# An edge loop over half blocks: bias and maxima joined on TensorE, all tile sums added by VectorE, gathers counted by halves

## The chip, the cores and the metric

The kernel runs on one core of a Trainium2 chip. The metric is the device time of one execution in microseconds (us), less being better. TensorE (PE) multiplies matrices, VectorE (DVE) and ScalarE (ACT) work element by element, GpSimd (POOL) issues the gathers and SyncE (SP) most of the other transfers.

## The reference

One graph-attention layer with three layer norms. There are 6,250 nodes of 256 features, 8 heads of 32, and 106,250 edges that arrive sorted by destination.

```
score = einsum('ehd,ehd->eh', K[src], Q[dst]) / sqrt(HD) + edge_bias
m     = segment_max(score, dst);  ex = exp(score - m[dst])
out   = segment_sum(ex / segment_sum(ex, dst)[dst] * V[src], dst) @ Wp + bp
h1    = layer_norm(x + out);  h2 = layer_norm(h1 + gelu(h1 @ W1 + b1) @ W2 + b2)
return layernorm(x + h2)
```

## The kernel before

A first part (`tables_and_projections`) makes K and V, which go to memory, and Q, which stays on chip in three bf16 parts, and it makes index tables for the edges. The last parts merge cut sums and run the dense layers over 50 node tiles. Between them stands `edge_loop`, which the change rewrites.

The edges are cut into 880 steps of up to 128 edges, each within one node tile of 125 nodes, and 8 steps make a block, so there are 110 blocks. For each block the five engines run one `slot`, each its own program in its own order, tied together by semaphores. They work ahead: in the slot of block b the scores of b+1 are finished and those of b+2 begun.

What a block needs, in the order of the data:

- POOL (`gather`, line 592) issues eight indirect transfers of 128 rows of K and V into one of three buffers `kv`. It waits for `kv_free`, which DVE raises after the last `weigh` of the block that used the buffer. All eight count on one semaphore.
- PE (`hot_rows`, `hot_mod`) builds one-hot matrices in one PSUM bank, `hot_ps`; ACT (`hot`) turns each into `pick_t` or `sum_w`.
- PE (`pick_q`) takes the Q rows of each edge, two steps at a time; before each it loads two tile numbers into registers (`load_tiles`).
- DVE multiplies K with Q (`multiply`), adds up each head (`reduce`), scales and adds the bias (`finish_score`).
- PE turns the scores (`turn_score`), DVE scans for segment maxima (`scan_forward`, `scan_back`), PE turns those (`turn_max`), DVE subtracts (`subtract_max`), ACT takes the exponential.
- DVE multiplies V with the exponentials (`weigh`, two steps at a time), PE adds up the edges of a node (`sums`, one of four PSUM banks `o_ps` a step), and the result is added to `t_acc`: DVE adds steps 0 to 5 (`accumulate`); for steps 6 and 7 PE adds the old value in PSUM (`add_sums`) and ACT writes it back (`put_sums`).
- ACT copies the lanes of nodes that are cut between steps (`copy_cut`). PE may refill a bank of `o_ps` only after that copy.

## Time and profile before

| | us |
|---|---|
| median of 3 runs (1983.8 to 1992.58) | 1989.78 |
| the profiled execution | 1988.4 |
| its span, first to last instruction | 1986.7 |
| first `weigh` of the edge loop starts at | 164.18 |
| `weigh` of the last block starts at | 1460.53 |

The profiled execution is the only one with a trace. Its span is the time between its first and last instruction, and 1.7 us of its time lie outside. Starts of instructions are counted from the beginning of the span. An engine starts its next instruction before the one before has fully ended, so what an instruction costs its engine is read from start to start, not from its own length.

### The profile page before, as it was taken

What the parts mean: (1) busy time and instruction counts of PE and PEld (TensorE: products, weight loads), DVE (VectorE), ACT (ScalarE), POOL (GpSimd) and SP (SyncE); (2) the same over time, 40 slices, a digit from 0 to 9 for tenths busy, and PEclk for the clock granted to TensorE, in tenths of its full rate; (3) what the DMA queues carried; (4) which work ended last, traced back from release to release, by engine and by line L of the source; (5) the groups of instructions that cost most, each with busy time, mean ns of one, the idle gap of its engine ahead of it and who ended that gap; (6) DMA issues with size and microseconds to landing.
All of it is one profiled execution on the core that took longest, in us unless ns stands there. A gap on an engine that the chain in (4) does not pass through costs nothing. (4 is left out here: it accounts for less than half of the span.)

```text
span 1986.7 us, 48901 instructions
## 1 busy us (share of the span) xinstructions
PE 1770.8 (89%) x10178; PEld 1222.2 (62%) x10178; DVE 1654.1 (83%) x3685; ACT 1066.8 (54%) x2579; POOL 1129.8 (57%) x1249
## 2 busy tenths in 40 slices
PE   7968999998999999999999999999954799999997
PEld 5854555555555555555555555555532799999997
DVE  5577998988998898898998989888856688888886
ACT  5554555555555555555555555555541455555554
POOL 3045666666666666666666666666612455555553
PEclk9988999999999999999999999999985799999999
DMA  8626676666766766666666666666645111111110
GB/s 264 228 65 166 187 190 182 186 184 177 189 187 176 190 183 177 185 188 188 183 186 183 184 191 179 183 187 183 183 129 159 51 47 46 44 45 46 46 47 24
DMA packets 159388, 299.04 MB, mean 151 GB/s; under 512 B 54809, under 2 KB 91534, under 8 KB 159357
## 3 DMA queue, kind: packets, MB, share of 16 engines
q0 software_dynamic: 71792, 238.49, 43.5%
q1 hardware_dynamic: 84997, 57.92, 10.2%
q10 hardware_dynamic: 2568, 2.25, 0.4%
q8 instruction: 14, 0.23, 0.0%
q14 instruction: 17, 0.14, 0.0%
HBM read 266.96 MB, written 31.62 MB: 150 GB/s over the span
## 5 line engine op out<-in xcount | busy, mean ns | idle before, releaser
L600 POOL DMA_INDIRECT b_kv<-d_kv,b_idx x880 | 847.9, 964 | 466.9 <-issue 254.0
L773 PE MATMUL b_o_ps<-b_xw,b_sum_w 128*128 128x264 f32 x1760 | 513.2, 414 | 25.8 <-ACT b_lanes L886 20.5
L886 ACT ACTIVATE b_lanes<-b_o_ps 32x264 f32<-32x264 f32 x880 | 325.6, 381 | 320.7 <-DVE t_acc L1014 299.7
L726 PE MATMUL b_q_ps<-q_parts,b_pick_t 128*128 x2640 | 401.9, 283 | 54.6 <-issue 37.5
L726 PEld LDWEIGHTS b_q_ps<-q_parts,b_pick_t 128*128 128x128 bf16 x2640 | 256.1, 97 | 242.7 <-issue 168.6
L956 DVE TENSOR_TENSOR b_prod<-b_kv,b_q_ps 128x512 f32<-128x512 f32 x440 | 299.8, 681 | 125.1 <-DMA b_kv<-d_kv,b_idx 87.2
L773 PEld LDWEIGHTS b_o_ps<-b_xw,b_sum_w 128*128 128x128 f32 x1760 | 300.6, 191 | 136.7 <-issue 40.8
L1002 DVE TENSOR_TENSOR b_xw<-b_kv,b_prob 128x528 f32<-128x528 f32 x440 | 310.6, 706 | 1.4 <-PE b_o_ps L782 1.1
L962 DVE TENSOR_REDUCE b_score<-b_prod 128x16 f32<-128x512 f32 x440 | 298.8, 679 | 4.0
L1014 DVE TENSOR_TENSOR t_acc<-t_acc,b_o_ps 128x264 f32 x660 | 275.0, 417 | 9.4 <-DVE t_acc L1014 0.6
L860 ACT ACTIVATE b_pick_t<-b_hot_ps,b_one 128x512 bf16<-128x512 f32 x221 | 151.9, 687 | 135.6 <-PE b_hot_ps L744 113.8
L1557 PE MATMUL n_up_ps<-n_h_t,w_W 128*128 128x125 f32 x1600 | 192.8, 279 | 0.5 <-ACT n_h_t L1601 0.5
L1557 PEld LDWEIGHTS n_up_ps<-n_h_t,w_W 128*128 128x128 f32 x1600 | 184.2, 193 | 2.8 <-ACT n_h_t L1601 0.7
L1488 POOL TENSOR_TENSOR n_rstd<-n_mv,n_power 125x1 f32<-125x1 f32 x150 | 94.0, 636 | 143.1 <-DVE n_mv L1667 143.1
L860 ACT ACTIVATE b_sum_w<-b_hot_ps,b_one 128x512 f32<-128x512 f32 x220 | 150.7, 685 | 43.1 <-PE b_hot_ps L754 43.1
L1609 ACT ACTIVATE n_act_t<-n_up_ps,w_b 128x125 f32<-128x125 f32 x400 | 113.4, 367 | 98.7 <-PE n_up_ps L1557 98.7
L782 PE MATMUL b_o_ps<-t_acc,b_keep_t 128*128 x440 | 157.0, 439 | 3.1 <-ACT t_acc L891 1.3
L744 PE MATMUL b_hot_ps<-b_lanes,b_grid 5*128 5x512 bf16 x221 | 86.1, 390 | 44.0 <-issue 31.2
L891 ACT ACTIVATE t_acc<-b_o_ps 128x264 f32 x220 | 86.1, 391 | 36.7 <-PE b_o_ps L782 33.0
L1654 DVE TENSOR_TENSOR n_act_lo<-n_act_t,n_act_hi 128x500 fp32r<-128x500 f32 x100 | 88.0, 880 | 5.6 <-ACT n_act_hi L1612 5.2
L782 PEld LDWEIGHTS b_o_ps<-t_acc,b_keep_t 128*128 128x128 f32 x440 | 65.7, 188 | 41.5 <-issue 30.1
L754 PE MATMUL b_hot_ps<-b_grid,b_lanes 5*128 5x128 bf16 x880 | 86.6, 217 | 1.7 <-ACT b_pick_t L860 0.9
(213 smaller groups left out, 2077.1 us busy)
## 6 DMA issues: line engine op xcount, KB each, us to landing
b_kv<-d_kv,b_idx POOLq DMA_INDIRECT x880
d_kv<-a_kvst SPq DMA_DIRECT2D x48, 260.0 KB, 3.5
n_t_in<-d_t SPq DMA_DIRECT2D x50, 128.9 KB
n_x_in<-in_x SPq DMA_DIRECT2D x50, 125.0 KB
out<-n_res SPq DMA_DIRECT2D x50, 125.0 KB
d_t<-t_acc SPq DMA_DIRECT2D x1, 5775.0 KB
a_raw<-in_xT SPq DMA_DIRECT2D x9, 640.0 KB, 6.5
b_lanes<-d_nq SPq DMA_DIRECT2D x111, 32.2 KB
```

What stands on the lines that cost most here:

```text
L600: nc.gpsimd.indirect_dma_start(out=kv[:, q * BLK + j, :], out_offset=None, in_=dram["kv"], in_offset=bass.IndirectOffsetOnAxis(ap=idx[:, q ...
L726: last = nc.tensor.matmul(q_ps[pair % 2][:, j % 2, :], pick_t[:, q, j * P:(j + 1) * P], q_parts[:, bass.ds(tile[j % 2], 1), part * DIM:(pa ...
L773: last = nc.tensor.matmul(o_ps[j % 4][:, 0:XC], sum_w[:, j * P:(j + 1) * P], xw[:, j % 4, :], start=True, stop=j < BY_PE)
L782: nc.tensor.matmul(o_ps[j % 4][:, 0:XC], keep_t[:], t_acc[:, bass.ds(tile[j - BY_PE], 1), :], start=False, stop=True).then_inc(summed, 1)
L860: nc.scalar.activation(dst, hot_ps[:], ACT.Relu, scale=-1.0, bias=one[:]).then_inc(hot_used, 1)
L886: nc.scalar.activation(lanes[96:P, j, :], o_ps[j % 4][96:P, 0:XC], ACT.Copy).then_inc(cut_copied, 1)
L956: V.tensor_tensor(prod[:, pair % 2], kv[:, q * BLK + 2 * pair:q * BLK + 2 * pair + 2, 0:DIM], q_ps[pair % 2][:], ALU.mult).then_inc(prod_d ...
L962: V.tensor_reduce(score[:, q, 2 * H * pair:2 * H * (pair + 1)], prod[:, pair % 2].rearrange("p s (h d) -> p (s h) d", d=HD), axis=AX.X, op ...
L1002: ins = V.tensor_tensor(xw[:, j % 4:j % 4 + 2, :].rearrange("p s (h c) -> p s h c", c=HC), kv[:, q * BLK + j:q * BLK + j + 2, DIM:KVC].rea ...
L1014: V.tensor_tensor(at, at, o_ps[j % 4][:, 0:XC].unsqueeze(1), ALU.add).then_inc(acc_done, 1)
L1557: ins = nc.tensor.matmul(up_ps[half][:, m, 0:NT], w1[:, c, f * P:(f + 1) * P], h1_t[:, c, :], start=(c == 0), stop=(c == KC - 1))
L1609: ins = nc.scalar.activation(act_t[:, f, :], up_ps[half][:, m, 0:NT], ACT.Gelu, bias=b1[:, f:f + 1])
```

## The change

- Gathers go by halves of a block: each half (4 steps) waits for `x_ready` of the `weigh` that frees its part of the buffer, and has its own semaphore. `multiply` waits for the half that it reads.
- `weigh` and `reduce` handle 4 steps in one instruction.
- The bias is joined on PE: `turn_score` is two fp32 matmuls that add into one bank (scores turned, and bias spread over the heads). The factor 1/sqrt(HD) is put into Q in the first part. `differences` makes score plus bias minus maximum by three fp32 matmuls in one bank, which the exponential reads. `finish_score`, `turn_max` and `subtract_max` are gone.
- `add_sums` and `put_sums` are gone; DVE adds all eight steps.
- PE loads all eight tile numbers of a block by one load (`regs`) instead of five loads of two.
- The order of each slot is new. The first part no longer turns the bias table on PE and copies it on ACT; POOL stores it unturned. The first three blocks and the last two are written out ahead of and behind the loop.

```diff
+                for h in range(2):
+                    pool.wait_ge(x_ready, 2 * b + h + 1)
+                    pool.sem_inc(pool_go, 1)
+                    for j in range(HALF * h, HALF * h + HALF):
+                        nc.gpsimd.indirect_dma_start(
+                            out=kv[:, q * BLK + j, :], out_offset=None, in_=dram["kv"],
+                            in_offset=bass.IndirectOffsetOnAxis(ap=idx[:, q, j:j + 1], axis=0)).then_inc(gathered[q][h], 16)
+            slots(pool, gather)
...
-            def turn_score(b, q):
-                pe.wait_ge(score_ready, b + 1)
+            def turn_score(b, turn, q):
+                pe.wait_ge(bias_in[q], 16 * turn + 16)
                 pe.sem_inc(pe_go, 1)
-                nc.tensor.transpose(score_t, score[:, q, :], ident[:]).then_inc(score_turned, 1)
-            def hot_rows(b, turn, q, half, n):
+                pe.wait_ge(reduced, 2 * b + 2)
+                nc.tensor.matmul(score_t, score[:], ident[:], start=True, stop=False)
+                nc.tensor.matmul(score_t, spread, bias[q], start=False, stop=True).then_inc(score_turned, 1)
...
-            def turn_max(b):
+            def differences(b, q):
+                if not (isinstance(b, int) and b == 0):
+                    pe.wait_ge(prob_ready, b)
                 pe.wait_ge(max_ready, b + 1)
-                pe.sem_inc(pe_go, 1)
-                nc.tensor.transpose(max_e, seg_max, ident[0:L, 0:L]).then_inc(max_turned, 1)
-            def sums(b, j, more):
-                if j % 4 == 0:
-                    pe.wait_ge(hot_used, 4 * b + (6 + j // 2 if more else 5 + j // 4))
-                pe.wait_ge(x_ready, BLK // 2 * b + j // 2 + 1)
-                for j in (j, j + 1):
+                nc.tensor.matmul(diff, ident[:], score[:], start=True, stop=False)
+                nc.tensor.matmul(diff, bias[q], spread, start=False, stop=False)
+                nc.tensor.matmul(diff, seg_max, minus, start=False, stop=True).then_inc(diff_ready, 1)
+            def sums(b, j0, more):
+                if j0 % HALF == 0:
+                    h = j0 // HALF
+                    pe.wait_ge(hot_used, 6 + h if isinstance(b, int) and b == 0 else 4 * b + (5 + 2 * h if more else 4 + h))
+                    pe.wait_ge(x_ready, 2 * b + h + 1 + 6)
+                for j in (j0, j0 + 1):
                     pe.wait_ge(cut_copied, BLK * b + j + 1)
-                    last = nc.tensor.matmul(o_ps[j % 4][:, 0:XC], sum_w[:, j * P:(j + 1) * P], xw[:, j % 4, :],
-                                            start=True, stop=j < BY_PE)
-                    if j < BY_PE:
-                        last.then_inc(summed, 1)
-            def add_sums(b, tile, j):
-                pe.wait_ge(acc_done, BLK * b + j + 1)
-                nc.tensor.matmul(o_ps[j % 4][:, 0:XC], keep_t[:], t_acc[:, bass.ds(tile[j - BY_PE], 1), :],
-                                 start=False, stop=True).then_inc(summed, 1)
-            def slot(b, turn, q, more, more2, more3):
+                    nc.tensor.matmul(o_ps[j % 4][:, 0:XC], sum_w[:, j * P:(j + 1) * P], xw[:, j, :],
+                                     start=True, stop=True).then_inc(sum_made, 1)
...
+            def slot(b, turn, q, first, more, more2):
                 q1, q2 = (q + 1) % RING, (q + 2) % RING
-                t1, t2 = turn + 1 if q >= 2 else turn, turn + 1 if q >= 1 else turn
-                n = 4 * b + 7
-                tile0 = load_tiles(turn, q, BY_PE // 2)
-                if more3:
-                    hot_rows(b + 2, t2, q2, 1, n)
+                t1, t2 = (turn + 1 if q >= 2 else turn), (turn + 1 if q >= 1 else turn)
+                n = 4 * b + 6
+                if more2:
+                    hot_rows(t2, q2, 0, n)
+                    ahead = regs(tiles[0:1, q2, :], tiles_in[q2], t2)
                 sums(b, 0, more)
+                if more2:
+                    pick_q(b + 2, q2, 0, ahead[0:2])
+                sums(b, 2, more)
                 if more:
-                    pick_q(b + 1, q1, 3, load_tiles(t1, q1, 3))
-                sums(b, 2, more)
+                    turn_score(b + 1, t1, q1)
+                    hot_mod(t1, q1, 0, n + (1 if more2 else 0))
                 if more2:
-                    pick_q(b + 2, q2, 0, load_tiles(t2, q2, 0))
+                    pick_q(b + 2, q2, 1, ahead[2:4])
                 sums(b, 4, more)
-                if more:
-                    hot_mod(t1, q1, 0, n + (1 if more3 else 0))
-                    turn_score(b + 1, q1)
                 if more2:
-                    pick_q(b + 2, q2, 1, load_tiles(t2, q2, 1))
-                if more3:
-                    hot_rows(b + 3, turn + 1, q, 0, n + 2)
+                    hot_rows(t2, q2, 1, n + 2)
                 sums(b, 6, more)
                 if more:
-                    turn_max(b + 1)
-                    hot_mod(t1, q1, 1, n + (3 if more3 else 1))
-                add_sums(b, tile0, 6)
+                    differences(b + 1, q1)
+                    hot_mod(t1, q1, 1, n + (3 if more2 else 1))
                 if more2:
-                    pick_q(b + 2, q2, 2, load_tiles(t2, q2, 2))
-                add_sums(b, tile0, 7)
+                    pick_q(b + 2, q2, 2, ahead[4:6])
+                    pick_q(b + 2, q2, 3, ahead[6:8])
...
             def exponential(b):
+                if not (isinstance(b, int) and b == 0):
+                    act.wait_ge(x_ready, 2 * b + 6)
                 act.wait_ge(diff_ready, b + 1)
-                nc.scalar.activation(prob[:], diff[:], ACT.Exp).then_inc(prob_ready, 1)
+                nc.scalar.activation(prob[:], diff, ACT.Exp).then_inc(prob_ready, 1)
...
-            def slot(b, turn, q, more, more3):
-                n = 4 * b + 7
-                act.wait_ge(tiles_in[q], 16 * turn + 16)
-                act.sem_inc(act_go, 1)
-                tile = nc.values_load_multi_w_load_instructions(
-                    tiles[0:1, q, BY_PE:BLK], engines=[mybir.EngineType.Activation], min_val=0, max_val=T_TILES - 1,
-                    skip_runtime_bounds_check_because="a count of at most T_TILES - 1 comparisons")[1]
-                if more3:
-                    hot_rows((q + 2) % RING, 1, n)
+            def slot(b, turn, q, first, more, more2):
+                q2 = (q + 2) % RING
+                n = 4 * b + 6
+                if more2:
+                    hot_rows(q2, 0, n)
                 copy_cut(b, 0)
+                if more:
+                    hot_mod(0, n + (1 if more2 else 0))
                 copy_cut(b, 1)
                 copy_cut(b, 2)
+                if more2:
+                    hot_rows(q2, 1, n + 2)
+                copy_cut(b, 3)
                 if more:
-                    hot_mod(0, n + (1 if more3 else 0))
-                copy_cut(b, 3)
-                if more3:
-                    hot_rows(q, 0, n + 2)
-                copy_cut(b, 4)
-                copy_cut(b, 5)
-                if more:
+                    keep_max(b + 1)
                     exponential(b + 1)
-                    keep_max(b + 1)
-                put_sums(b, 6, tile)
-                if more:
-                    hot_mod(1, n + (3 if more3 else 1))
-                copy_cut(b, 6)
-                put_sums(b, 7, tile)
-                copy_cut(b, 7)
-            for n in range(5):
+                    hot_mod(1, n + (3 if more2 else 1))
+                for j in range(4, BLK):
+                    copy_cut(b, j)
...
                 dve.wait_ge(prob_ready, b + 1)
                 weigh(0)
                 if more:
-                    multiply(b + 1, q1, 2)
-                weigh(2)
+                    multiply(b + 1, t1, q1, 2)
+                    multiply(b + 1, t1, q1, 3)
                 dve.wait_ge(tiles_in[q], 16 * turn + 16)
                 dve.sem_inc(dve_go, 1)
                 tile = nc.values_load_multi_w_load_instructions(
-                    tiles[0:1, q, 0:BY_PE], engines=[DVE], min_val=0, max_val=T_TILES - 1,
+                    tiles[0:1, q, :], engines=[DVE], min_val=0, max_val=T_TILES - 1,
                     skip_runtime_bounds_check_because="a count of at most T_TILES - 1 comparisons")[1]
                 if more:
-                    reduce(b + 1, q1, 2)
+                    reduce(b + 1, 1)
                 accumulate(0)
-                if more:
-                    multiply(b + 1, q1, 3)
-                weigh(4)
+                weigh(1)
                 accumulate(1)
-                if more:
-                    reduce(b + 1, q1, 3)
                 accumulate(2)
                 if more:
-                    finish_score(b + 1, t1, q1)
+                    scan_forward(b + 1, t1, q1)
                 accumulate(3)
-                weigh(6)
-                accumulate(4)
-                dve.wait_ge(x_ready, BLK // 2 * b + BLK // 2)
-                dve.sem_inc(kv_free, 1)
-                if more:
-                    scan_forward(b + 1, t1, q1)
-                accumulate(5)
                 if more:
                     scan_back(b + 1, q1, True)
                 if more2:
-                    dve.wait_ge(gathered[q2], BLK * 16 * t2 + BLK * 16)
-                    multiply(b + 2, q2, 0)
-                if more:
-                    subtract_max(b + 1, q1)
+                    multiply(b + 2, t2, q2, 0)
+                accumulate(4)
                 if more2:
-                    reduce(b + 2, q2, 0)
-                    multiply(b + 2, q2, 1)
-                    reduce(b + 2, q2, 1)
-            dve.sem_inc(acc_done, 1)
-            dve.wait_ge(gathered[0], BLK * 16)
-            for pair in range(4):
-                multiply(0, 0, pair)
-                reduce(0, 0, pair)
-            finish_score(0, 0, 0)
+                    multiply(b + 2, t2, q2, 1)
+                for j in range(5, BLK):
+                    accumulate(j)
+                if more2:
+                    reduce(b + 2, 0)
```

Three places of the order on the engines, as the programs stand. First PE at the start of a slot. Before: `b_tiles` are the tile numbers, `b_hot_ps` the one-hot bank, `b_o_ps` the sums.

```order
L713 TENSOR_LOAD b_tiles [waits tiles_in0]
L743 ISA
L744 MATMUL b_hot_ps<-b_lanes,b_grid 128x512 [waits hot_used]
L768 REGISTER_ALU
L769 REGISTER_ALU [waits hot_used]
L772 ISA [waits x_ready]
L773 MATMUL b_o_ps<-b_xw,b_sum_w 128x264 [waits cut_copied]
```

And now, where the load takes eight numbers:

```order
L747 ISA [waits row_in2]
L748 MATMUL b_hot_ps<-b_lanes,b_grid 128x512 [waits hot_used]
L714 TENSOR_LOAD b_tiles [waits tiles_in2]
L778 REGISTER_ALU
L780 ISA [waits hot_used]
L783 ISA [waits x_ready]
L784 MATMUL b_o_ps<-b_xw,b_sum_w 128x264 [waits cut_copied]
```

The load moved from ahead of the one-hot matmul to between it and the first sums.

Second, ACT in the middle of a slot, where `b_lanes<-b_o_ps` is `copy_cut`, and `b_pick_t` and `b_sum_w` are one-hot results. Before, the copies of steps 2, 3 and 4 (the last row):

```order
L859 REGISTER_ALU
L860 ACTIVATE b_sum_w<-b_hot_ps,b_one 128x512 [waits hot_made]
L882 REGISTER_ALU
L886 ACTIVATE b_lanes<-b_o_ps 32x264 [waits acc_done]
L859 REGISTER_ALU
L860 ACTIVATE b_pick_t<-b_hot_ps,b_one 128x512 [waits hot_made]
L882 REGISTER_ALU
L886 ACTIVATE b_lanes<-b_o_ps 32x264 [waits cut_stored1,acc_done]
```

Now, from the copy of step 2 on:

```order
L878 ACTIVATE b_lanes<-b_o_ps 32x264 [waits acc_done]
L848 REGISTER_ALU
L849 ACTIVATE b_pick_t<-b_hot_ps,b_one 128x512 [waits hot_made]
L874 REGISTER_ALU
L878 ACTIVATE b_lanes<-b_o_ps 32x264 [waits acc_done]
L868 REGISTER_ALU
L869 ISA [waits max_ready]
L869 ACTIVATE b_lanes<-b_lanes 64x2
L862 ISA
L864 ACTIVATE b_prob<-b_turn_ps 128x64 [waits diff_ready,x_ready]
```

The copy of step 3 stood ahead of the `pick_t` result; now it stands behind it. The PE program has the one-hot matmul for that result between the sums of steps 4 and 5 and those of steps 6 and 7.

Third, DVE where it adds sums. Before, steps 3, 4 and the scan (`b_xw` is `weigh`):

```order
L1014 TENSOR_TENSOR t_acc<-t_acc,b_o_ps 128x264
L1002 TENSOR_TENSOR b_xw<-b_kv,b_prob 128x528 [waits summed]
L1010 REGISTER_ALU
L1014 ISA [waits acc_done,summed]
L1014 TENSOR_TENSOR t_acc<-t_acc,b_o_ps 128x264
L1043 ISA
L977 REGISTER_ALU [waits x_ready,nq_in1]
L978 SCALAR_TENSOR_TENSOR b_lanes<-b_lanes,b_turn_ps 64x128 [waits score_turned]
```

Now, the additions of steps 6 and 7 and what follows them:

```order
L977 REGISTER_ALU
L979 REGISTER_ALU [waits sum_made]
L981 ISA [waits acc_done]
L981 TENSOR_TENSOR t_acc<-t_acc,b_o_ps 128x264
L977 REGISTER_ALU
L981 ISA [waits acc_done,sum_made]
L981 TENSOR_TENSOR t_acc<-t_acc,b_o_ps 128x264
L938 REGISTER_ALU
L942 TENSOR_REDUCE b_score<-b_prod 128x32 [waits diff_ready,prod_done]
```

Between two additions there stood another instruction of DVE; now steps 1 and 2, and 5, 6 and 7, follow one another.

## Rows read from the trace of the kernel before

**Rows 1.** The page, part 1: busy us, share of the span, instructions.

```profile
PE 1770.8 (89%) x10178; PEld 1222.2 (62%) x10178; DVE 1654.1 (83%) x3685; ACT 1066.8 (54%) x2579; POOL 1129.8 (57%) x1249
```

**Rows 2.** Stretches: loop, one block, a slow stretch; busy by engine, PEclk, DMA, GB/s.

```profile
164.18:1460.53 1296.35, 1189.05 (x6081) 707.70 (x6082) 1153.64 (x2395) 730.45 (x1737) 825.10 (x856) 0.99 0.67 182
809.33:820.75 11.42, 10.61 (x56) 6.48 (x56) 10.62 (x23) 6.34 (x15) 7.05 (x9) 1.00 0.67 180
474.42:477.84 3.42, 3.42 (x12) 2.42 (x11) 2.12 (x5) 0.88 (x2) 2.45 (x3) 0.50 0.81 212
```

**Rows 3.** Groups by line: busy us, mean ns; idle before, by releaser.

```profile
L600 POOL DMA_INDIRECT b_kv<-d_kv,b_idx x880 | 847.9, 964 | 466.9 <-issue 254.0 <-DVEq L1044 212.9
...
L956 DVE TENSOR_TENSOR b_prod<-b_kv,b_q_ps 128x512 f32<-128x512 f32 x440 | 299.8, 681 | 125.1 <-DMA b_kv<-d_kv,b_idx 87.2 <-PE b_q_ps L726 34.3
...
L1014 DVE TENSOR_TENSOR t_acc<-t_acc,b_o_ps 128x264 f32 x660 | 275.0, 417 | 9.4 <-DVE t_acc L1014 0.6 <-PE b_o_ps L773 0.4
```

**Rows 4.** VectorE in order of time in one block: start, us long, idle before.

```profile
814.78 0.22 DVE L970 SCALAR_TENSOR_TENSOR b_score<-b_score,b_bias 128x64 f32<-128x64 f32 x1
815.08 0.43 DVE L1014 TENSOR_TENSOR t_acc<-t_acc,b_o_ps 128x264 f32 x1
...
817.95 0.69 DVE L956 TENSOR_TENSOR b_prod<-b_kv,b_q_ps 128x512 f32<-128x512 f32 x1 [0.50 <-DMA b_kv<-d_kv,b_idx]
```

**Rows 5.** VectorE in the last block, two additions running.

```profile
1464.42 0.42 DVE L1014 TENSOR_TENSOR t_acc<-t_acc,b_o_ps 128x264 f32 x1
1465.06 0.43 DVE L1014 TENSOR_TENSOR t_acc<-t_acc,b_o_ps 128x264 f32 x1 [0.21 <-DVE t_acc L1014]
```

**Rows 6.** TensorE in order of time, one block and one later row.

```profile
809.82 0.38 PE L744 MATMUL b_hot_ps<-b_lanes,b_grid 5*128 5x512 bf16 x1 [0.67 <-issue]
...
815.61 0.30 PE L735 MATMUL b_turn_ps<-b_ident,b_score 128*64 128x128 f32 x1
816.12 0.93 PE L726 MATMUL b_q_ps<-q_parts,b_pick_t 128*128 x6 [0.22 <-issue]
816.99 0.38 PE L744 MATMUL b_hot_ps<-b_lanes,b_grid 5*128 5x512 bf16 x1
817.30 1.16 PE L773 MATMUL b_o_ps<-b_xw,b_sum_w 128*128 128x264 f32 x4
818.39 0.27 PE L762 MATMUL b_turn_ps<-b_ident,b_lanes 64*128 64x64 f32 x1
818.60 0.39 PE L754 MATMUL b_hot_ps<-b_grid,b_lanes 5*128 5x128 bf16 x4
818.92 0.71 PE L782 MATMUL b_o_ps<-t_acc,b_keep_t 128*128 x2
819.47 0.82 PE L726 MATMUL b_q_ps<-q_parts,b_pick_t 128*128 x6
820.29 0.71 PE L782 MATMUL b_o_ps<-t_acc,b_keep_t 128*128 x2
821.16 0.38 PE L744 MATMUL b_hot_ps<-b_lanes,b_grid 5*128 5x512 bf16 x1 [0.16 <-issue]
...
833.82 0.48 PE L773 MATMUL b_o_ps<-b_xw,b_sum_w 128*128 128x264 f32 x1 [0.58 <-ACT b_lanes L886]
```

**Rows 7.** Register loads of tile numbers: count, min/median/max ns, first and last start.

```profile
L713 PEldq TENSOR_LOAD <-b_tiles x550: 529/536/732, 140.4 to 1461.9; - x184
...
L1024 DVEq TENSOR_LOAD <-b_tiles x110: 802/807/1054, 164.9 to 1462.4; - x110
```

**Rows 8.** TensorE in a dense layer: fp32 matmuls of 125 columns, 32 together.

```profile
1701.13 3.83 PE L1557 MATMUL n_up_ps<-n_h_t,w_W 128*128 128x125 f32 x32
```

**Rows 9.** ScalarE in order of time: a one-hot result, and copies of cut lanes.

```profile
817.41 0.69 ACT L860 ACTIVATE b_pick_t<-b_hot_ps,b_one 128x512 bf16<-128x512 f32 x1 [0.60 <-PE b_hot_ps L744]
818.12 0.66 ACT L886 ACTIVATE b_lanes<-b_o_ps 32x264 f32<-32x264 f32 x2
...
833.28 0.38 ACT L886 ACTIVATE b_lanes<-b_o_ps 32x264 f32<-32x264 f32 x1
```

More of the change, by code:

```diff
@@ L25 @@
 EPS = 1e-5
+SCALE = float(1.0 / np.sqrt(HD))
 NT = 125
@@ L594, in gather @@
+            def gather(b, turn, q, *ends):
                 pool.wait_ge(idx_in[q], 16 * turn + 16)
                 pool.sem_inc(pool_go, 1)
-                pool.wait_ge(kv_free, b + 1)
-                pool.sem_inc(pool_go, 1)
-                for j in range(BLK):
-                    nc.gpsimd.indirect_dma_start(
-                        out=kv[:, q * BLK + j, :], out_offset=None, in_=dram["kv"],
-                        in_offset=bass.IndirectOffsetOnAxis(ap=idx[:, q, j:j + 1], axis=0)).then_inc(gathered[q], 16)
@@ L824, in _ @@
-            for half in range(2):
-                hot_mod(0, 0, half, 5 + half)
-            pe.wait_ge(hot_used, 8)
-            pe.sem_inc(summed, 4)
-            for pair in range(2, 4):
-                pick_q(0, 0, pair, load_tiles(0, 0, pair))
-            turn_score(0, 0)
-            turn_max(0)
-            for pair in range(3):
-                pick_q(1, 1, pair, load_tiles(0, 1, pair))
-            with pe.Fori(0, TURNS) as k:
-                for q in range(RING):
-                    slot(RING * k + q, k, q, True, True, True)
@@ L838, in _ @@
-            for b in range(RING * TURNS, BLOCKS):
-                slot(b, TURNS, b % RING, b + 1 < BLOCKS, b + 2 < BLOCKS, False)
+            for n in range(4):
+                hot_rows(0, n // 2, n % 2, n)
+                if n == 1:
+                    every = regs(tiles[0:1, 0, :], tiles_in[0], 0)
+                if n >= 2:
+                    for pair in (2 * (n - 2), 2 * (n - 2) + 1):
+                        pick_q(0, 0, pair, every[2 * pair:2 * pair + 2])
+            for half in range(2):
+                hot_mod(0, 0, half, 4 + half)
@@ L841, in _ @@
+            turn_score(0, 0, 0)
+            differences(0, 0)
+            every = regs(tiles[0:1, 1, :], tiles_in[1], 0)
+            for pair in range(4):
+                pick_q(1, 1, pair, every[2 * pair:2 * pair + 2])
+            slots(pe, slot)
             pe.wait_ge(max_kept, BLOCKS)
```

264 lines of the change are left out of this document (125 added, 139 removed).

## The prediction

> **What bounds the kernel now.** I read the page first [rows 1]. TensorE is busy for 89% of the span and VectorE for 83%, so neither has much to give, and an average over all stages does not say which one sets the pace. The loop over edges does most of it, so I cut it out: from the start of the first `weigh` to the start of the last it takes 1296.35 us for 109 blocks, or 11.89 us a block [rows 2]. In it TensorE is busy 1189 us and VectorE 1154 us. Everything below is worked out per block and then taken times 109.
>
> Who ends a block's waits? By groups, `multiply` (L956) sat 87.2 us waiting for gathered rows and 34.3 us for Q rows, while the additions to `t_acc` (L1014) waited 9.4 us in all [rows 3]. So VectorE is held mostly by gathers, 0.79 us a block. The gathers take 8 x 0.964 us plus an "issue" pause each, and 212.9 us of GpSimd's idle time ends with `kv_free` [rows 3]: it waits for VectorE, then VectorE waits for it. TensorE in the block that begins at 809.82 goes round in 11.34 us (809.82 to 821.16) with no wait marked but "issue" [rows 6]. That is the point to keep in mind: take the gather wait away, and TensorE's own round of some 11.3 us is what comes next.
>
> **The change, part by part.**
>
> Gathers by halves. The first half may start after the first `weigh` of a block instead of the last, and VectorE asks for the halves at different times. Eight gathers with their pauses fit well into a block (1.25 us each, as 847.9 us busy and the 254.0 us of issue over 880 give, or 10.0 us). I take the gather wait as gone. On VectorE that is worth 0.50 us in the block of rows 4, 0.79 on average. It reaches the end only if TensorE's round is shorter.
>
> VectorE's round. The block from 809.33 to 820.75 took 11.42 us [rows 2], of which 0.50 was the gather wait [rows 4]: 10.92. `finish_score` goes, 0.30 from its start to the next [rows 4]; `subtract_max`, an operation of the same shape, I count at 0.15 (between 0 and 0.30). Two additions are added, at 0.42 each [rows 3], or 0.84. Three additions now stand directly behind another, and such a pair starts 0.64 apart [rows 5], 0.22 more than its length: 0.66. `weigh` and `reduce` are merged from eight instructions to four. An operation of 512 elements takes 681 ns and one of 264 takes 417 [rows 3], so 1.06 ns an element and 0.14 us fixed; four fewer save between 0 (if the fixed part overlapped anyway) and 0.56; I take 0.3. The sum is 10.92 - 0.30 - 0.15 + 0.84 + 0.66 - 0.30 = 11.67; with the bounds 11.3 to 12.1. VectorE therefore gains about as much from the lost gather wait as it pays for the additions.
>
> TensorE's round, from 11.34 us [rows 6]:
> - `add_sums` twice: 818.92 to 819.47 and 820.29 to 821.16, so -0.55 and -0.87. The second holds the exposed part of a register load.
> - The load ahead of the second `pick_q`: `turn_score` to the next takes 0.51 (815.61 to 816.12, "issue" 0.22), `turn_max` without a load 0.21 (818.39 to 818.60): -0.30.
> - The one load of eight numbers. Loads of two take 536 ns on TensorE's queue, loads of six 807 ns on VectorE's [rows 7]. That is 68 ns a number, so I estimate 0.94 us for eight. Where is it covered? In the old place a load left TensorE idle for 0.67 us (809.82), that is its 0.54 and about 0.13 of register steps [rows 6]. In the new place only the one-hot matmul runs ahead of it, and the sums wait behind it. I take 0.94 + 0.13 = +1.07; the ends are 0.67 (as for two) and 1.3 (as if two numbers were 0.27 each way dearer).
> - `turn_score` becomes two fp32 matmuls. Each fp32 matmul is two instructions (x4 for two steps at 817.30 [rows 6]), the old turn was one. The 32 instructions of 125 columns took 3.83 us, 0.12 each [rows 8]. Four make 0.48 instead of 0.21: +0.27.
> - `differences`: three matmuls, six instructions of 64 columns. At 0.12 they make 0.72 instead of 0.21: +0.51. If columns alone counted it would be half of that, 0.36 (+0.15); with a full weight load exposed for each, at most twice (+1.2).
> - The register steps of the other loads, now gone, and those between two `pick_q` that now follow one another, I set against each other: 0, within 0.3 either way.
>
> That is 11.34 - 1.42 - 0.30 + 1.07 + 0.27 + 0.51 = 11.47, about where it was. But the order of the slot adds a wait. ScalarE now makes the second `pick_t` half before it copies the cut of step 3, and TensorE needs that copy for the sums of step 7, since the bank is the same. TensorE issues the one-hot matmul, and then: ScalarE starts 0.42 later (816.99 to 817.41), copies 0.71 after that (818.12), the copy takes 0.38, and TensorE starts 0.16 after its end (833.28 + 0.38 to 833.82) [rows 6, 9]. Together 1.67 us. Meanwhile TensorE has the one-hot matmul (0.31) and the sums of step 6 (half of 1.09, 0.55) [rows 6]. It stands still for 0.8 us in every block. Behind that wait are queued `differences`, the second `hot_mod` and two `pick_q`, so the exponential and the next block's products come later as well. What is late next is VectorE: it waits for sums, not for rows. TensorE's round is 12.3 us; the bounds of its terms added at their ends give 11.2 and 13.4.
>
> The longer round decides: 12.3 against VectorE's 11.7 and GpSimd's 10.0. Over the loop, (12.3 - 11.89) x 109 = +45 us. The first part loses turns and copies that lie beside its matmuls; the lead-in may begin after half a block's gathers instead of all eight, some 4 x 1.25 = 5 us earlier at best. I count both together as -3 (0 to -8). The profiled execution took 1988.4 us, so 2030. The median of the runs shown is 1989.8, 1.4 above it, which I leave out.
>
> A rule to weigh here. The loads in this trace rise from 536 to 807 ns between two and six numbers [rows 7]. The Trainium skill ("DMA: Bandwidth & Descriptors", Latency and other measured facts) gives a `tensor_load` a floor of about 600 ns that unrolling is meant to spread. By that the eight numbers would cost little more than two, and the sum would be about 0.35 us a block lower. The trace's load of six lies above that floor, which is why the forecast does not use it.
>
> **The rivals.**
>
> (a) VectorE decides, and it is faster. The place is the start of a slot: if TensorE has to wait there for the first `weigh` in any case, or its sequencer runs far enough ahead, the load costs nothing, and TensorE's round falls to 12.3 - 1.07 = 11.2, under VectorE's. Then 11.5 us a block (VectorE's 11.7, or its low end 11.3) gives 1988.4 - 0.39 x 109 - 3 = 1943. For it: the pick at 819.47 has a load ahead of it as well, and no idle time shows there, since 0.71 us of matmul covers it [rows 6]. Against: the cover here is a one-hot matmul of 0.38. It decides when less than 0.66 us of the added 1.07 and 0.8 shows.
>
> (b) The load is flat: eight numbers cost what two do. TensorE's round is 11.9, and the time 1988.4 + 0 - 3 = 1985, no change. For it: one instruction either way. Against: 807 ns for six. The floor in the Trainium skill, cited above, comes to this rival.
>
> (c) The clock. TensorE would now stand still twice in each block, about 1.1 and 0.8 us. In the loop of before the granted clock was 0.99 on average, but there is a stretch of 3.42 us at 0.50, 1.2 GHz [rows 2], and it began behind waits for gathered rows. A stretch like it does the work of half its length, so it costs about 1.7 us. One in every third block would add 62 us: 2092. For it: the idle time is of that order. Against: the loads and waits of before, 0.67 and 0.58 us [rows 6], left it at 0.99.
>
> **How the numbers follow.** Forecast, TensorE's round at 12.3: 0.58, its own range 2000 to 2070. Rival (a) 0.20, (b) 0.10, (c) 0.12. A measurement here can tell about 0.5%, 10 us, from no change. Faster takes (a): 0.20. Same takes (b) and the low edge of the forecast: 0.13. Slower takes the rest: 0.67. The range for 8 in 10 must reach into both sides: 1943 to 2095.
>
> **What would show it.** Right: `multiply` no longer waits for gathers; blocks are about 12.3 us apart; the new load takes 0.9 us or more and the sums behind it start 1.4 us after the one-hot matmul; the sums (L784) wait some 0.8 us a block for ScalarE's copy; VectorE waits for sums of steps 4 to 7. Wrong: if TensorE's idle time at the slot start is short, or ends with VectorE's `weigh`, it is (a); if the load is 0.54 us long, (b); if the granted clock of the loop falls under 0.95, (c). If the six instructions of `differences` take over 1 us, the sign stands and the size is too small.

## The result, and the profile after

The changed kernel takes 1924.07 us (median of 4 runs, 1922.24 to 1927.73) against 1989.3 us (4 runs, 1983.8 to 1992.58): a ratio of 0.968, 95% interval 0.965 to 0.970. It is 3.2% faster, where 2030 us, slower, was forecast. The profiled execution took 1923.88 us, its span 1922.2.

Page, part 1 (busy us, share of the span, instructions), to hold against [rows 1]:

```profile
PE 1705.0 (89%) x10610; PEld 1248.5 (65%) x10610; DVE 1674.8 (87%) x3245; ACT 963.5 (50%) x2351; POOL 1172.7 (61%) x1253
```

The loop from the first `weigh` to the last, and one block, as in [rows 2] (us, busy us by engine, PEclk, DMA share, GB/s; PEclk is the clock granted to TensorE, as a share of 2.4 GHz):

```profile
153.37:1399.12 1245.75, 1126.83 (x6514) 732.82 (x6513) 1174.06 (x1961) 631.40 (x1520) 868.70 (x861) 0.99 0.70 191
803.98:815.35 11.37, 10.26 (x62) 6.70 (x60) 10.77 (x19) 5.81 (x15) 8.10 (x9) 1.00 0.71 195
```

Of the 64.5 us that the span lost, 50.6 are in the loop (1296.35 to 1245.75; 11.43 us a block in place of 11.89), 10.8 lie ahead of it (164.18 to 153.37) and the rest behind it. The blocks have become even: the middle one of the 109 distances between first `weigh`s is 11.37 us, and eight in ten lie between 11.371 and 11.376.

By line, as in [rows 3]:

```profile
L784 PE MATMUL b_o_ps<-b_xw,b_sum_w 128*128 128x264 f32 x1760 | 544.2, 414 | 119.9 <-ACT b_lanes L878 59.8 <-DVE b_xw L970 58.6 <-ACT b_pick_t L849 0.9
L981 DVE TENSOR_TENSOR t_acc<-t_acc,b_o_ps 128x264 f32 x880 | 370.4, 421 | 60.8 <-DVE t_acc L981 24.7 <-PE b_o_ps L784 6.1 <-issue 0.2
L933 DVE TENSOR_TENSOR b_prod<-b_kv,b_q_ps 128x512 f32<-128x512 f32 x440 | 286.8, 671 | 11.6 <-PE b_q_ps L728 10.8
```

The multiplies (L933) no longer wait for gathered rows at all, 87.2 us before. TensorE's sums (L784), which waited 25.8 us in all before, now wait 59.8 us for ScalarE's copies and 58.6 us for `weigh`. The sums before:

```profile
L773 PE MATMUL b_o_ps<-b_xw,b_sum_w 128*128 128x264 f32 x1760 | 513.2, 414 | 25.8 <-ACT b_lanes L886 20.5 <-DVE b_xw L1002 2.5 <-issue 0.3
```

TensorE in one block now shows both places, as the idle time in brackets:

```profile
801.13 0.71 PE L784 MATMUL b_o_ps<-b_xw,b_sum_w 128*128 128x264 f32 x2 [0.54 <-ACT b_lanes L878]
801.68 0.33 PE L769 MATMUL b_turn_ps<-b_score,b_ident 128*128 128x64 f32 x2
...
802.67 0.39 PE L758 MATMUL b_hot_ps<-b_grid,b_lanes 5*128 5x128 bf16 x4
802.99 1.49 PE L728 MATMUL b_q_ps<-q_parts,b_pick_t 128*128 x12
804.41 0.39 PE L748 MATMUL b_hot_ps<-b_lanes,b_grid 5*128 5x512 bf16 x1
805.36 1.15 PE L784 MATMUL b_o_ps<-b_xw,b_sum_w 128*128 128x264 f32 x4 [0.57 <-DVE b_xw L970]
...
807.99 0.43 PE L739 MATMUL b_turn_ps<-b_ident,b_score 128*64 128x128 f32 x2
808.36 0.43 PE L740 MATMUL b_turn_ps<-b_lanes 8*64 8x128 f32 x2
808.72 0.39 PE L758 MATMUL b_hot_ps<-b_grid,b_lanes 5*128 5x128 bf16 x4
809.04 0.83 PE L728 MATMUL b_q_ps<-q_parts,b_pick_t 128*128 x6
809.71 1.30 PE L784 MATMUL b_o_ps<-b_xw,b_sum_w 128*128 128x264 f32 x4
```

The sums behind the new register load (805.36) start when `weigh` is done, not when the load is. The loads themselves, as in [rows 7], TensorE's (L714) and VectorE's (L990), both of eight numbers now:

```profile
L714 PEldq TENSOR_LOAD <-b_tiles x110: 587/591/779, 136.7 to 1378.4; - x110
L990 DVEq TENSOR_LOAD <-b_tiles x110: 593/598/844, 153.7 to 1399.2; - x110
```

VectorE meanwhile goes from one operation to the next:

```profile
802.84 1.22 DVE L942 TENSOR_REDUCE b_score<-b_prod 128x32 f32<-128x1024 f32 x1
803.98 1.25 DVE L970 TENSOR_TENSOR b_xw<-b_kv,b_prob 128x1056 f32<-128x1056 f32 x1
805.15 1.27 DVE L933 TENSOR_TENSOR b_prod<-b_kv,b_q_ps 128x512 f32<-128x512 f32 x2
...
809.10 1.00 DVE L981 TENSOR_TENSOR t_acc<-t_acc,b_o_ps 128x264 f32 x2
810.01 0.41 DVE L950 TENSOR_TENSOR_SCAN b_lanes<-b_lanes,b_turn_ps 64x128 f32<-64x128 f32 x1
```

Two things had to be found out: what the gain came from, and what sets 11.37 us now.

### The profile page after: what moved, and what is told of

Same layout as the page of the kernel before. It is cut to its first block and busy times, and to the rows that moved or that the text cites. A ratio compares the mean times of both kernels' runs of the same rounds, so it can differ in the third digit from the quotient of the medians.

```text
span 1922.2 us, 47780 instructions
## 1 busy us (share of the span) xinstructions
PE 1705.0 (89%) x10610; PEld 1248.5 (65%) x10610; DVE 1674.8 (87%) x3245; ACT 963.5 (50%) x2351; POOL 1172.7 (61%) x1253
## 5 line engine op out<-in xcount | busy, mean ns | idle before, releaser
L609 POOL DMA_INDIRECT b_kv<-d_kv,b_idx x880 | 886.9, 1008 | 364.6 <-issue 253.5
L784 PE MATMUL b_o_ps<-b_xw,b_sum_w 128*128 128x264 f32 x1760 | 544.2, 414 | 119.9 <-ACT b_lanes L878 59.8
L784 PEld LDWEIGHTS b_o_ps<-b_xw,b_sum_w 128*128 128x128 f32 x1760 | 283.0, 190 | 282.9 <-ACT b_lanes L878 232.4
L878 ACT ACTIVATE b_lanes<-b_o_ps 32x264 f32<-32x264 f32 x880 | 291.1, 376 | 267.9 <-DVE t_acc L981 260.0
L981 DVE TENSOR_TENSOR t_acc<-t_acc,b_o_ps 128x264 f32 x880 | 370.4, 421 | 60.8 <-DVE t_acc L981 24.7
L728 PE MATMUL b_q_ps<-q_parts,b_pick_t 128*128 x2640 | 355.7, 279 | 0.0
L933 DVE TENSOR_TENSOR b_prod<-b_kv,b_q_ps 128x512 f32<-128x512 f32 x440 | 286.8, 671 | 11.6 <-PE b_q_ps L728 10.8
L942 DVE TENSOR_REDUCE b_score<-b_prod 128x32 f32<-128x1024 f32 x220 | 268.4, 1220 | 12.5 <-PE b_turn_ps L771 2.9
L970 DVE TENSOR_TENSOR b_xw<-b_kv,b_prob 128x1056 f32<-128x1056 f32 x220 | 275.0, 1250 | 0.0
L864 ACT ACTIVATE b_prob<-b_turn_ps 128x64 f32<-128x64 f32 x110 | 24.6, 223 | 169.3 <-PE b_turn_ps L771 169.3
L758 PE MATMUL b_hot_ps<-b_grid,b_lanes 5*128 5x128 bf16 x880 | 87.2, 218 | 0.8 <-ACT b_sum_w L849 0.8
L1442 POOL TENSOR_TENSOR n_h_b<-n_h,w_b 125x256 f32<-125x256 f32 x50 | 49.8, 995 | 58.7 <-DVE n_h L1625 58.7
L1512 PE MATMUL n_down_ps<-w_W_hi,n_act_lo 128*125 128x256 f32 x400 | 72.4, 303 | 1.0
```

What stands on the lines that cost most here:

```text
L609: nc.gpsimd.indirect_dma_start(out=kv[:, q * BLK + j, :], out_offset=None, in_=dram["kv"], in_offset=bass.IndirectOffsetOnAxis(ap=idx[:, q ...
L728: last = nc.tensor.matmul(q_ps[pair % 2][:, j % 2, :], pick_t[:, q, j * P:(j + 1) * P], q_parts[:, bass.ds(tile[n], 1), part * DIM:(part + ...
L784: nc.tensor.matmul(o_ps[j % 4][:, 0:XC], sum_w[:, j * P:(j + 1) * P], xw[:, j, :], start=True, stop=True).then_inc(sum_made, 1)
L878: nc.scalar.activation(lanes[96:P, j, :], o_ps[j % 4][96:P, 0:XC], ACT.Copy).then_inc(cut_copied, 1)
L933: V.tensor_tensor(prod[:, at:at + 2, :], kv[:, q * BLK + 2 * pair:q * BLK + 2 * pair + 2, 0:DIM], q_ps[pair % 2][:], ALU.mult).then_inc(pr ...
L942: V.tensor_reduce(score[:, HALF * H * h:HALF * H * (h + 1)], prod[:].rearrange("p s (h d) -> p (s h) d", d=HD), axis=AX.X, op=ALU.add).the ...
```

## The experiments

Theory 1: the gathers' round trip set the pace before, VectorE's own round sets it now. Theory 2: the gain is TensorE's lighter queue. Theory 3 is the prediction's: TensorE's round, with its wait for ScalarE's copy, sets the pace. Theory 4 came after the first runs. Ratios are to the kernel before, with 95% intervals. "us a block" is (start of the last block's first `weigh` - start of the first block's) / 109 in the profiled execution; "middle" is the middle one of the 109 distances.

| kernel | median us | ratio | us a block | middle |
|---|---|---|---|---|
| before | 1989.3 | | 11.89 | 11.82 |
| changed | 1924.07 | 0.968 (0.965-0.970) | 11.43 | 11.37 |
| a_whole | 2000.53 | 1.006 (1.004-1.007) | 12.12 | 12.04 |
| a_wait_whole | 1921.45 | 0.965 (0.964-0.967) | 11.44 | 11.37 |
| a_cut3 | 1906.76 | 0.959 (0.957-0.960) | 11.26 | 11.26 |
| a_spread1 | 1921.62 | 0.968 (0.963-0.972) | 11.38 | 11.38 |
| a_spread2 | 1866.04 | 0.938 (0.936-0.940) | 10.89 | 10.90 |
| a_spread2_seven | 1866.42 | 0.938 (0.936-0.939) | 10.89 | 10.90 |
| a_seven | 1921.67 | 0.965 (0.963-0.967) | 11.39 | 11.38 |
| a_twice | 1919.41 | 0.965 (0.963-0.966) | 11.38 | 11.37 |
| a_loads2 | 1978.77 | 0.993 (0.992-0.995) | 11.92 | 11.75 |
| a_loads3 | 2163.05 | 1.086 (1.085-1.088) | 13.61 | 14.19 |
| a_four | 1996.92 | 1.003 (1.001-1.005) | 12.11 | 11.76 |
| b_halves | 1951.82 | 0.981 (0.979-0.983) | 11.55 | 11.50 |
| b_merge | 1982.94 | 0.997 (0.996-0.999) | 11.97 | 12.17 |
| b_both | 1918.74 | 0.964 (0.963-0.966) | 11.25 | 11.16 |

**The halves.** a_whole undoes them in the changed kernel:

```diff
-                    pool.wait_ge(x_ready, 2 * b + h + 1)
+                    pool.wait_ge(x_ready, 2 * b + 2)
...
                     dve.wait_ge(gathered[q][pair // 2], HALF * 16 * turn + HALF * 16)
+                    dve.wait_ge(gathered[q][1], HALF * 16 * turn + HALF * 16)
```

> The changed kernel with the halves undone and all else kept: a block's eight gathers are issued only after its second weigh, and its first multiply waits for all eight. Theory 1 (the gather's round trip set the pace before, VectorE's own round of 11.37 us sets it now): from a weigh's end to the multiply that reads the rows took 13.7 us before, VectorE's way from there to the next weigh takes 9.55 us in the changed kernel, two rounds in all, so (13.7 + 9.55) / 2 = 11.64 us a block; with 14.3 us for the trip it is 11.92. That is 1950 to 1985 us, and a wait for b_kv of 30 us or more is back ahead of the multiplies. Theory 2 (the gain came from TensorE's lighter queue, one load of registers in place of five, and the gathers were hidden anyway): 1924 us, within 0.5%.

Measured 2000.53 us: 76 us lost, more than all that the change gained. The multiplies wait for rows again, 86 times:

```profile
L934 DVE TENSOR_TENSOR b_prod<-b_kv,b_q_ps 128x512 f32<-128x512 f32 x440 | 290.6, 681 | 87.0 <-DMA b_kv<-d_kv,b_idx 81.8 <-PE b_q_ps L728 4.3 <-issue 0.6
```

Theory 2 falls as the whole story. The size is above the 26 to 61 us expected; a block took 12.04, not 11.64 to 11.92. Little of it is TensorE's clock, 0.97 over this kernel's loop against 0.99: the 68 blocks in which the granted clock was 0.97 or more took 12.02 us on average too. Where the expectation fell short was not found out.

a_wait_whole has only the second of the two edits.

> The changed kernel, but the first multiply of a block waits for all eight gathers; the gathers are still issued in two halves, each after its own weigh. Theory 1: the last gather is issued at 815.30 and takes some 4 us to land, the multiply that reads it starts at 822.4, so nothing is late: 1924 us, within 0.5%. If the wait by halves (not the issue by halves) were what counts, part of the loss of the kernel with both undone shows here: 1935 to 1985 us. Theory 2: 1924 us.

Measured 1921.45 us, no loss. So it is the earlier issue that counts; with it, waiting half by half adds nothing. The wait by halves without the earlier issue was not run.

b_halves makes the same edit in the kernel before (one `kv_free` after the `weigh` of steps 2 and 3, one after the last; it also joins four semaphores that nothing waits for).

> The kernel before with nothing changed but the gathers: the first four of a block are issued after its weigh of steps 2 and 3, the other four after that of steps 6 and 7, and the multiplies wait for their own half. Theory 1 (the round trip of the gathers set the pace): VectorE's wait of 0.50 to 0.79 us a block goes, and the next bound is TensorE's round of 11.34 us: 109 x 0.50 to 0.55 = 55 to 60 us less, 1930 to 1937 us. Theory 2 (the gathers were hidden anyway): 1989 us, within 0.5%.

b_merge joins three of its loads there: `ahead = load_tiles(t2, q2, 0, 3)` ahead of the first `pick_q`, and `ahead[2:4]`, `ahead[4:6]` for the next two.

> The kernel before with three of TensorE's five loads of two register values joined into one load of six, ahead of the first pick_q of the block after next; nothing else is changed. Theory 2 (the loads in TensorE's queue set the pace): two loads of 0.54 us less, and a longer one, 0.5 to 1.0 us a block, 55 to 109 us less: 1880 to 1935 us. Theory 1 (the gathers' round trip sets the pace): 1989 us, within 0.5%.

b_both does both.

> The kernel before with the gathers in halves and with three of TensorE's five register loads joined into one. Theory 4 (the gathers' trip came first and TensorE's queue with its loads right behind it, so either relief alone is mostly lost to the other): the halves alone left TensorE waiting for its own queue for 0.6 us a block, so this kernel gains what neither did alone: 0.2 to 0.5 us a block below the 11.55 of the halves, 1900 to 1930 us. If the two are independent, 1951.8 - 7.2 = 1945 us.

Measured: -38, -7 and -71 us. After the halves TensorE's picks wait for nothing marked but their own queue, "issue" in the first row by line below (b_halves): 36.7 us, as before (37.5), while the 8.9 us for VectorE are gone. After the merge VectorE waits longer for rows, 103.9 us in place of 87.2 (b_merge, whose traced execution took 1997.22 us, 14 above its median):

```profile
L726 PE MATMUL b_q_ps<-q_parts,b_pick_t 128*128 x2640 | 396.6, 281 | 44.7 <-issue 36.7
```

```profile
L957 DVE TENSOR_TENSOR b_prod<-b_kv,b_q_ps 128x512 f32<-128x512 f32 x440 | 299.9, 682 | 155.2 <-DMA b_kv<-d_kv,b_idx 103.9 <-PE b_q_ps L726 46.0
```

Together they give 26 us more than the sum of the two. The gathers came first, TensorE's loads right behind them. And 1918.7 us is what the whole change reaches. In the loop the two edits even do better, 11.25 us a block for 11.43; the changed kernel makes up for it with a shorter lead-in (153.37 us for 163.34). What its other parts, four steps at once, the joins on TensorE and the additions on VectorE, give or cost one by one was not run.

**What sets 11.37 us.** a_cut3 takes the 0.54 us wait away:

```diff
+                copy_cut(b, 3)
                 if more2:
                     hot_rows(q2, 1, n + 2)
-                copy_cut(b, 3)
```

> The changed kernel with ScalarE's fourth copy of a cut put ahead of the one-hot rows' second half, which takes away the 0.54 us that TensorE waits before the sums of step 7. Theory 1 (VectorE's round of 11.37 us sets the pace and TensorE waits for it): 1924 us, within 0.5%, and TensorE waits longer before the block's first sums (0.57 us becomes about 1.1). Theory 3 (the prediction's: TensorE's round with this stall in it sets the pace): 0.54 x 109 = 59 us less, 1865 us.

a_spread1 shortens VectorE's round instead:

```diff
                 accumulate(1)
-                accumulate(2)
                 if more:
                     scan_forward(b + 1, t1, q1)
-                accumulate(3)
+                accumulate(2)
                 if more:
                     scan_back(b + 1, q1, True)
+                accumulate(3)
                 if more2:
                     multiply(b + 2, t2, q2, 0)
```

> The changed kernel with VectorE's order changed in one stretch: the forward scan moves between the additions of steps 1 and 2, and the backward scan and the first multiply follow one place earlier, so one pair of additions no longer stands back to back. Theory 1 (VectorE's own round sets the pace): the pair costs 0.57 to 0.60 us from start to start and an addition before another kind 0.34, so 0.23 to 0.26 us a block, 25 to 28 us: 1896 to 1899 us. Theories 2 and 3 (TensorE or its queue sets the pace): 1924 us, within 0.5%.

Measured 1906.76 and 1921.62 us. The first lies between theory 1 (1924) and theory 3 (1865); the second is what theories 2 and 3 said, and not theory 1. No theory so far fits both. In a_spread1 the 0.25 us saved came back as a wait at the next `reduce`, for TensorE's differences (L771):

```profile
803.84 0.43 DVE L981 TENSOR_TENSOR t_acc<-t_acc,b_o_ps 128x264 f32 x1 [0.21 <-DVE t_acc L981]
804.58 1.22 DVE L942 TENSOR_REDUCE b_score<-b_prod 128x32 f32<-128x1024 f32 x1 [0.32 <-PE b_turn_ps L771]
```

In the changed kernel this wait is too short to be marked. From the last addition to the `reduce` it takes 0.51 us, where a_cut3 takes 0.35 (806.26 to 806.61):

```profile
813.71 0.43 DVE L981 TENSOR_TENSOR t_acc<-t_acc,b_o_ps 128x264 f32 x1 [0.21 <-DVE t_acc L981]
814.22 1.22 DVE L942 TENSOR_REDUCE b_score<-b_prod 128x32 f32<-128x1024 f32 x1
```

So there is a chain through three engines: `weigh` (VectorE), the sums behind it (805.36) and TensorE's work up to the one-hot matmul, ScalarE's `pick_t` and copy of cut 3, the sums of step 7 (801.13, a block earlier), `differences`, `reduce` (it overwrites the scores that `differences` reads), the next `weigh`. It takes 11.37 us, and VectorE's own round, as a_cut3 shows, was 0.1 us under it. a_cut3 shortened the chain and ran into VectorE at 11.26, and TensorE's only wait in a block became the one for `weigh`:

```profile
809.12 1.15 PE L784 MATMUL b_o_ps<-b_xw,b_sum_w 128*128 128x264 f32 x4 [1.21 <-DVE b_xw L970]
```

a_spread1 shortened VectorE and ran into the chain. (A second buffer for the scores, which would by the argument cut the chain elsewhere, was not tried.) In a_cut3 GpSimd showed almost no wait either, so theory 4 counted its gathers as a third cycle, of 11.2 us. a_spread2 shortens the first two:

```diff
-                for j in range(5, BLK):
-                    accumulate(j)
+                accumulate(5)
+                accumulate(6)
                 if more2:
                     reduce(b + 2, 0)
+                accumulate(7)
```

(with the edits of a_cut3 and a_spread1).

> The changed kernel with ScalarE's fourth copy of a cut ahead of the one-hot rows' second half, and with VectorE's additions spread out: scan, scan, multiply, multiply and the first reduce now stand between the additions of steps 1 to 7, so that only one pair is left back to back in place of three. Theory 4 (three cycles lie within 0.2 us of each other: the chain weigh, sums, copy of the cut, sums of step 7, differences, reduce, weigh at 11.37 us; VectorE's own round at 11.2; GpSimd's eight gathers at 11.2): the chain falls to 10.8 and VectorE's round to 10.7, but eight gathers still take 11.2, so 11.2 x 109: 1900 to 1907 us, no better than the copy moved alone. Theory 1 (VectorE's round alone sets the pace): 0.5 us a block less than the 11.25 us of that kernel, 55 us: 1852 us.

> The same as the kernel with both the copy moved and the additions spread, but with seven gathers in each block: the rows of step 7 of every block are not gathered and stay zero, so this kernel leaves an eighth of the edges' keys and values out. Theory 4: with GpSimd's round 1.25 us shorter the other cycles decide, the chain at 10.8 and VectorE at 10.7 us: (11.25 - 10.8) x 109 = 49 us less, 1850 to 1862 us. If the gathers don't set that kernel's pace: the same time as with eight of them, within 0.5%.

> The changed kernel with seven gathers in each block (the rows of step 7 of every block are left out and stay zero). Theory 4 (the chain through TensorE and ScalarE's copy sets 11.37 us, GpSimd has 1.13 us to spare at the end of a block): 1924 us, within 0.5%. If GpSimd's round is what sets the pace already: up to 1.13 us a block less, 1800 to 1900 us.

Measured 1866.04, 1866.42 and 1921.67 us. The first two cycles were right in kind: 10.90 us a block (10.8 and 10.7 expected), 58 us under the changed kernel. Of its edits a_cut3 is worth 17 us alone and a_spread1 2 us, no more than the noise; its last edit, the `reduce` between the additions of steps 6 and 7, was not run alone. The third cycle was wrong: with or without the eighth gather the time is the same. GpSimd in a_spread2 shows no idle time but "issue", and yet sets nothing; its rows just last longer (1056 ns on average where the changed kernel has 1008), so here a long row of a gather is no proof of work. The gathers by line, and TensorE's only wait in a block:

```profile
L609 POOL DMA_INDIRECT b_kv<-d_kv,b_idx x880 | 929.3, 1056 | 269.6 <-issue 269.6
```

```profile
808.48 1.15 PE L784 MATMUL b_o_ps<-b_xw,b_sum_w 128*128 128x264 f32 x4 [0.91 <-DVE b_xw L970]
```

TensorE waits for `weigh`; VectorE decides. a_spread2 beats both kernels.

**The register load.** a_four has a load of two ahead of each `pick_q` (`pick_q(b + 2, q2, 0, regs(tiles[0:1, q2, 0:2], ...))` and so on).

> The changed kernel with four loads of two register values, one ahead of each pick_q, in place of one load of eight. Theory 1: TensorE's queue gets longer by 4 x 0.54 - 0.59 = 1.57 us a block and some of its picks go back from 0.66 to 0.82-0.87 us, against which stand the 0.57 and 0.54 us that TensorE waits now: 0 to 0.6 us a block, 1924 to 1990 us. Theory 2 (the loads taken off TensorE's queue are the gain): all of it is lost again, 1985 us or more.

a_twice issues the load of eight twice.

> The changed kernel with TensorE's load of eight registers issued twice in each block, one right behind the other (the first one's values are not used). The prediction's term (the load stands in TensorE's path at 0.94 us, or at the 0.59 us that the trace of the changed kernel shows): 0.59 to 0.94 x 109 = 64 to 102 us more, 1988 to 2026 us. Theory 1 (the load runs while TensorE still has matmuls queued, and VectorE sets the pace): one load fits into the cover, 1.41 us of pick_q matmuls and the 0.57 us wait for the weigh, so two of 0.59 fit as well: 1924 us, within 0.5%.

a_twice told nothing: its trace holds 110 loads, one a block, so the unused one never reached it. All but the changed kernel again, it came out 4.7 us under it: differences of that size mean nothing here.

```profile
L714 PEldq TENSOR_LOAD <-b_tiles x110: 587/590/776, 136.8 to 1374.3; - x110
```

So two kernels followed in which every load feeds a `pick_q`:

```diff
                     ahead = regs(tiles[0:1, q2, :], tiles_in[q2], t2)
+                    again = regs(tiles[0:1, q2, :], tiles_in[q2], t2)
...
-                    pick_q(b + 2, q2, 2, ahead[4:6])
-                    pick_q(b + 2, q2, 3, ahead[6:8])
+                    pick_q(b + 2, q2, 2, again[4:6])
+                    pick_q(b + 2, q2, 3, again[6:8])
```

> The changed kernel with two loads of eight registers in each block, one right behind the other, and both used: the first feeds the picks of pairs 0 and 1, the second those of pairs 2 and 3. The step of the prediction that failed says that a load there stands in TensorE's path at its full length: 0.59 us and 0.15 of semaphore steps, (0.59 to 0.74) x 109 = 64 to 81 us more, 1988 to 2005 us. The view from the trace after: the first load ends at 804.57, its last register step at 804.73, and the sums wait until 805.36 for the weigh, so there are some 0.6 us left before a load shows: 0 to 0.15 us a block, 1924 to 1940 us.

> The same with three loads of eight, all used (pair 0; pair 1; pairs 2 and 3). If the cover of some 0.6 us is all there is, it is used up by the second load, and the third shows at its full length, 0.59 to 0.74 us a block: 64 to 81 us over the kernel with two loads, and the sums then start behind the load and no longer behind the weigh. If the loads are free wherever they stand: 1924 us again, within 0.5%.

Measured 1978.77 and 2163.05 us. The middle block of a_loads2 takes 11.75 us: of the second load's 0.74 us (0.59 and its semaphore steps) 0.38 show, so the first had 0.36 us of cover to spare. In a_loads3 an undisturbed block takes 12.53 (825.93 to 838.46 below), 0.78 more: the third load is bare. What nobody expected is the rest: the whole loss is 55 and 239 us, 0.5 and 2.2 us a block. In a_loads3 the loads account for 1.16 us a block (12.53 - 11.37), 126 us, and some 113 us are left. TensorE in a_loads3, two blocks:

```profile
825.93 1.15 PE L784 MATMUL b_o_ps<-b_xw,b_sum_w 128*128 128x264 f32 x4 [1.76 <-ACT b_pick_t L851]
826.92 0.82 PE L728 MATMUL b_q_ps<-q_parts,b_pick_t 128*128 x6
...
838.46 1.62 PE L784 MATMUL b_o_ps<-b_xw,b_sum_w 128*128 128x264 f32 x4 [1.73 <-ACT b_pick_t L851]
839.87 1.49 PE L728 MATMUL b_q_ps<-q_parts,b_pick_t 128*128 x6
...
852.67 2.12 PE L784 MATMUL b_o_ps<-b_xw,b_sum_w 128*128 128x264 f32 x4 [0.33 <-issue]
```

The first block shows the loads alone. In the second, behind the same standstill, the picks take 1.49 instead of 0.82 us, and the block 14.21 us. That is the clock. The loop of a_loads3, its first block above, and 4 us behind the second standstill (columns as in the first such fence; PEclk is third from the end):

```profile
154.09:1637.68 1483.59, 1285.17 (x6514) 818.81 (x6513) 1192.23 (x1960) 631.28 (x1520) 883.40 (x860) 0.88 0.59 160
825.93:838.46 12.53, 10.26 (x60) 6.70 (x61) 10.83 (x19) 5.82 (x14) 8.06 (x9) 1.00 0.64 176
838.46:842.46 4.00, 4.00 (x14) 2.94 (x14) 3.00 (x4) 0.38 (x1) 3.09 (x4) 0.57 0.55 146
```

PEclk is 0.88 over this loop, 1.00 in the first block and 0.57 behind the standstill; in the changed kernel's loop it is 0.99. The same for the loops of a_four, a_whole and a_spread2, the last without a loss:

```profile
152.70:1472.86 1320.16, 1223.56 (x6514) 748.69 (x6513) 1176.60 (x1961) 631.72 (x1520) 869.88 (x861) 0.96 0.66 180
```

```profile
155.75:1476.96 1321.21, 1157.75 (x6514) 747.07 (x6513) 1174.21 (x1961) 632.44 (x1520) 892.23 (x859) 0.97 0.66 179
```

```profile
153.07:1339.79 1186.72, 1087.03 (x6518) 737.40 (x6515) 1150.97 (x1960) 625.62 (x1520) 910.46 (x861) 1.00 0.73 200
```

a_four's 73 us are therefore two things: 0.39 us in the middle block (42 us), the loads in TensorE's queue, and the rest in the 23 blocks in which the granted clock was under 0.97; they took 13.39 us on average.

The merge in b_merge was not free either: its joined loads of six numbers take 0.82 us each on TensorE's queue, more than a load of eight.

## Why the prediction was wrong

The sign was wrong. The step that failed is "the one load of eight numbers ... I take 0.94 + 0.13 = +1.07", and with it "the longer round decides".

- **Gathers: right.** The wait is gone, and a_whole shows that the earlier issue is worth 76 us here.
- **The load: +1.07 forecast, nothing on the path.** Its length was off: 591 ns, not 940; the slope from two to six numbers in [rows 7] doesn't hold, as eight cost VectorE 598 ns where six had cost 807. The Trainium skill ("DMA: Bandwidth & Descriptors", Latency and other measured facts) puts the floor of a `tensor_load` at about 600 ns; the loads of eight agree with it, those of two (536 ns) lie a little below and the load of six (807 ns) well above. Nor was the load exposed, which weighs more. The prediction counted one one-hot matmul of 0.38 us as its cover. In the trace TensorE's sequencer runs ahead of the array: the load runs from 803.98 to 804.57, while the last of twelve `pick_q` matmuls and the one-hot still fill the array (to 804.8), and behind the load the sums wait for `weigh` in any case. a_loads2 and a_loads3 show the cover and its end. Rival (a) had named just this place; it got 0.20. Its 11.5 us a block was near (11.43), though the chain decides and VectorE lies 0.1 us under it.
- **The picks: not in the sum.** Six matmuls of a `pick_q` take 0.67 us (809.04 to 809.71), before 0.82 (819.47 to 820.29 in [rows 6]). With no load between them four picks save some 0.6 us a block. The prediction had set this part at 0.
- **`turn_score` and `differences`: too cheap.** 0.73 us (807.99 to 808.72) for 0.48, and 0.99 (801.68 to 802.67) for 0.72.
- **ScalarE's copy: right in place, 0.54 us for 0.8.** It was on the path: without it (a_cut3) 17 us go, and 58 once VectorE gives way too (a_spread2).
- **VectorE's round: 11.67 forecast.** Where VectorE decides (a_cut3) it is 11.26, just under the low bound of 11.3. From start to start eight additions take 3.46 us there (2.20 for six in the block of [rows 2]): +1.26, where 0.84 + 0.66 was forecast. The merged `weigh` and `reduce` save 0.27, near the 0.30. The rest, 0.22 us, lies in the multiplies and scans, which the sum took as unchanged.
- **"TensorE's round is 12.3": the way of adding was wrong too.** The rounds of engines were summed one by one and the longest taken. The real cycle leaves TensorE behind `differences`, goes through `reduce` and `weigh` and comes back at the sums. What TensorE does meanwhile, the second `hot_mod`, two picks, a one-hot and the load, 2.7 us from 802.67 to 805.36, is off the path.
- **Lead-in: -3 forecast, -10.8 measured.** The kernel before with halves alone starts its loop 1.4 us earlier (162.81 for 164.18). What gives the other 9 us (fewer turns and copies, gathers issued from 129.51 instead of 133.02) was not tried apart.
- **Rival (c), the clock:** not here, PEclk stays at 0.99. In a_loads3, where the load is exposed, TensorE stands still for 1.7 us and the clock goes down in most blocks, which goes with some 113 us beside the 126 of the loads. That the standstill alone does it is not shown: a_cut3 stands still for 1.21 us in a block, and PEclk is 1.00 over its loop.

## What to carry to other kernels

Before the longest engine round is taken as the next bound, follow the chain of waits across engines: work of the slow engine that lies beside another engine's part of the chain is free, and only what stands on the chain counts. When two cycles are within a per cent of each other, an edit to one of them brings little alone (17 and 2 us), and edits to both pay (58 us), so test them together before dropping one. A register load is judged by what its queue still holds and by who waits behind it, not by its length.
